# The last group's expert layer computed densely, one expert at every ninth block of the sorted groups

### What does this kernel compute?

```python
x = x + gnn(layernorm(x), adj, adj, W1, W2, W3)      # three layers, relu between
tokens = layernorm(x)                                # x below is this sum of tokens
logits = tokens @ router_w.T
rw, re = top_k(softmax(logits), 2)
rw = rw / rw.sum(-1)
out = tokens
for e in range(8):
    h = gelu(tokens @ w1[e] + b1[e])                 # 128 -> 128
    y = h @ w2[e] + b2[e]                            # 128 -> 128
    out = out + combine[:, e] * y                    # combine: rw at the two chosen experts, else 0
x = x + out
```

### What was edited?

The last group is no longer sorted. Its 512 tokens go through all eight experts, each as one 128x512 up product, one gelu, a bias product and four down products, and are added to a running sum with a gate that is zero for the experts not chosen. Expert e's up product stands ahead of block 9 + 9e, its down products two blocks later. The sum is stored with one direct DMA. Only 15 groups are sorted, and only partly filled last slots are listed, so that the number of blocks falls from 92 to 87. The second list comes behind block 8.

```diff
-    BLOCKS = TOKENS // P + PAIRS
-    SLOTS = TOKENS // P + 2
+    SORTED = GROUPS - 1
+    BLOCKS = SORTED * T // P + PAIRS - 1
+    SLOTS = SORTED * T // P + 2
     NOWHERE = PAIRS * SLOTS - 1
+    RECIPROCAL_BITS = 20
+    RECIPROCAL = -(-(1 << RECIPROCAL_BITS) // SLOTS)
...
-    SURE = TOKENS // P - (PAIRS - 1)
+    SURE = SORTED * T // P - (PAIRS - 1)
...
-    LIST_BEHIND = 12
+    LIST_BEHIND = 8
+    DENSE_FROM = 9
+    DENSE_EVERY = 9
+    DENSE_DOWN = 2
     FILLS = ((0, PAIRS // 2), (PAIRS // 2, PAIRS))
     FILLS_AT_ONCE = 2
-    FILL_BEHIND = 14
+    FILL_BEHIND = 12
...
+        def dense_at(j, behind):
+
+            e, off = divmod(j - behind - DENSE_FROM, DENSE_EVERY)
+            return e if 0 <= e < E and off == 0 else None
...
-                    for group in range(GROUPS - ROW_BUFS, GROUPS):
+                    for group in range(SORTED - ROW_BUFS, SORTED):
...
+                if j == BLOCKS - 2:
+                    sp.wait_ge(dense_added, E)
+                    sp.dma_start(out[(GROUPS - 1) * T:GROUPS * T].rearrange("(p b) f -> p b f", b=B),
+                                 dense_sum[:]).then_inc(dense_stored, DONE)
...
-            power(GROUPS - 2)
+            power(SORTED - 1)
             store_block(1)
-            residual(GROUPS - 1)
-            token_ids(GROUPS - 1)
-            place_rows(GROUPS - 2)
+            place_rows(SORTED - 1)
             store_block(2)
             power(GROUPS - 1)
-            store_block(3)
-            place_rows(GROUPS - 1)
-            for j in range(4, BLOCKS):
+            for j in range(3, BLOCKS):
                 store_block(j)
...
+            def gate():
+
+                links = [0]
+
+                def link(instruction):
+                    links[0] += 1
+                    instruction.then_inc(gate_link, 1)
+                    dve.wait_ge(gate_link, links[0])
+
+                dve.wait_ge(logits_product, GROUPS)
...
+                nc.vector.tensor_tensor(gap[:], best[:, :, 1], best[:, :, 0], ALU.subtract).then_inc(gap_done, 1)
...
+                dve.wait_ge(second_done, GROUPS)
+                link(nc.vector.tensor_scalar(pair_sum[:], second[:], 1.0, GUARD, ALU.add, ALU.max))
+                link(nc.vector.reciprocal(first_gate[:], pair_sum[:]))
+                link(nc.vector.tensor_tensor(second_gate[:], second[:], first_gate[:], ALU.mult))
+                nc.vector.tensor_tensor(gates_of[0][:], gates_of[0][:],
+                                        first_gate[:].unsqueeze(2).to_broadcast([P, B, E]), ALU.mult)
+                link(nc.vector.tensor_tensor(gates_of[1][:], gates_of[1][:],
+                                             second_gate[:].unsqueeze(2).to_broadcast([P, B, E]), ALU.mult))
+                nc.vector.tensor_tensor(gates[:], gates_of[0][:], gates_of[1][:], ALU.add).then_inc(gates_done, 1)
...
+            def dense_base():
+                dve.wait_ge(xhat2_done, GROUPS)
+                nc.vector.tensor_tensor(dense_sum[:], x1[:], rows[(GROUPS - 1) % ROW_BUFS][:, :, 0:F],
+                                        ALU.add).then_inc(dense_base_done, 1)
+
+            def dense_add(e):
+                dve.wait_ge(dense_y_product, e + 1)
+                if e == 0:
+                    dve.wait_ge(gates_done, 1)
+                    dve.wait_ge(dense_base_done, 1)
+                else:
+                    dve.wait_ge(dense_added, e)
+                for b in range(B):
+                    last = nc.vector.scalar_tensor_tensor(
+                        dense_sum[:, b, :], dense_y_ps[:, b * F:(b + 1) * F], gates[:, b, e:e + 1],
+                        dense_sum[:, b, :], ALU.mult, ALU.add)
+                last.then_inc(dense_added, 1)
...
-                dve.wait_ge(ends_moved, (EARLY_GROUPS, GROUPS)[i])
+                dve.wait_ge(ends_moved, (EARLY_GROUPS, SORTED)[i])
...
+                    nc.vector.scalar_tensor_tensor(partly[:], rounded[:], -ROUND, ends[:], ALU.add,
+                                                   ALU.is_lt).then_inc(begins_left, 1)
+                    dve.wait_ge(begins_left, 2)
+                    nc.vector.tensor_scalar(lengths[1][:, PAD + PAIRS:], partly[:], float(P), None, ALU.mult)
+                    nc.vector.scalar_tensor_tensor(class_ends[1][:, PAIRS:], partly[:], float(P),
+                                                   begins[1][:, PAIRS:2 * PAIRS], ALU.mult, ALU.add)
...
-            choose(GROUPS - 2)
+            choose(SORTED - 1)
             block_weigh(1)
             second_norm(GROUPS - 1)
             block_weigh(2)
             block_weigh(3)
-            weigh(GROUPS - 2)
-            find_places(GROUPS - 2)
+            weigh(SORTED - 1)
+            find_places(SORTED - 1)
+            list_rest()
             block_weigh(4)
-            list_rest()
-            block_weigh(5)
-            choose(GROUPS - 1)
-            block_weigh(6)
-            block_weigh(7)
-            weigh(GROUPS - 1)
-            find_places(GROUPS - 1)
-            block_weigh(8)
             list_ends(1)
             list_sums(1, 0, 2)
-            block_weigh(9)
+            block_weigh(5)
             list_sums(1, 2, 4)
-            block_weigh(10)
+            block_weigh(6)
             list_sums(1, 4, 6)
-            block_weigh(11)
+            block_weigh(7)
             list_rows(1)
-            for j in range(12, BLOCKS):
+            for j in range(8, BLOCKS):
+                if j == LIST_BEHIND + 1:
+                    list_out(1)
+                    dense_base()
+                    gate()
+                if dense_at(j, DENSE_DOWN) is not None:
+                    dense_add(dense_at(j, DENSE_DOWN))
                 block_weigh(j)
-                if j == LIST_BEHIND:
-                    list_out(1)
...
+            def dense_hidden(e):
+                act.wait_ge(dense_hid_product, e + 1)
+                if e == 0:
+                    act.wait_ge(up_loaded, 2 * DONE)
+                if e >= 2:
+                    act.wait_ge(dense_y_product, e - 1)
+                nc.scalar.activation(dense_hid[e % 2][:], dense_hid_ps[:], ACT.Gelu,
+                                     bias=b1_sb[:, e:e + 1]).then_inc(dense_hid_ready, 1)
...
+                if dense_at(j, 0) is not None:
+                    dense_hidden(dense_at(j, 0))
...
+            def dense_up(e):
+                if e == 0:
+                    pe.wait_ge(up_loaded, 2 * DONE)
+                    pe.wait_ge(xt_ready, GROUPS)
+                else:
+                    pe.wait_ge(dense_hid_ready, e)
+                nc.tensor.matmul(dense_hid_ps[:], up_sb[:, e * P:(e + 1) * P], xt[:], start=True,
+                                 stop=True).then_inc(dense_hid_product, 1)
+
+            def dense_down(e):
+                pair, t = next((q, place) for q, both in enumerate(PAIR_EXPERTS)
+                               for place in range(TOP) if both[place] == e)
+                if e == 0:
+                    pe.wait_ge(x1_done, GROUPS)
+                    pe.wait_ge(list_ready, 2)
+                else:
+                    pe.wait_ge(dense_added, e)
+                nc.tensor.matmul(dense_y_ps[:].rearrange("p (b f) -> p b f", b=B), ones[:],
+                                 b2_sb[:, pair, t * F:(t + 1) * F].unsqueeze(1).to_broadcast([P, B, F]),
+                                 start=True, stop=False, skip_group_check=True)
+                pe.wait_ge(dense_hid_ready, e + 1)
+                for b in range(B):
+                    last = nc.tensor.matmul(dense_y_ps[:, b * F:(b + 1) * F], dense_hid[e % 2][:, b * P:(b + 1) * P],
+                                            down_sb[:, pair, t * F:(t + 1) * F], start=False, stop=True,
+                                            skip_group_check=True)
+                last.then_inc(dense_y_product, 1)
...
+                    if dense_at(j, DENSE_DOWN) is not None:
+                        dense_down(dense_at(j, DENSE_DOWN))
+                    if dense_at(j, 0) is not None:
+                        dense_up(dense_at(j, 0))
...
-            rank_tokens(GROUPS - 2)
+            rank_tokens(SORTED - 1)
             run_blocks(3, 4)
             turn(GROUPS - 1)
             run_blocks(4, 5)
             route(GROUPS - 1)
-            run_blocks(5, 8)
-            rank_tokens(GROUPS - 1)
-            run_blocks(8, BLOCKS)
+            run_blocks(5, BLOCKS)
```

More of the change, by code:

```diff
@@ L17, in gnn_moe_kernel @@
     pair_b2: bass.AP,
+    up: bass.AP,
+    b1: bass.AP,
     out: bass.AP,
@@ L48, in gnn_moe_kernel @@
     PAIRS = E * (E - 1) // 2
+    PAIR_EXPERTS = [(i, j) for i in range(E) for j in range(i + 1, E)]
     TOKENS = GROUPS * T
-    BLOCKS = TOKENS // P + PAIRS
-    SLOTS = TOKENS // P + 2
+    SORTED = GROUPS - 1
+    BLOCKS = SORTED * T // P + PAIRS - 1
+    SLOTS = SORTED * T // P + 2
     NOWHERE = PAIRS * SLOTS - 1
+    RECIPROCAL_BITS = 20
+    RECIPROCAL = -(-(1 << RECIPROCAL_BITS) // SLOTS)
     EARLY_GROUPS = 13
@@ L119, in gnn_moe_kernel @@
```

(57 more changed lines are left out.)

### What does the profiler show before the change?

The page is one execution under the profiler, slowest core; times in us unless marked ns, Lnnn a source line. Parts: engine busy times, 40 slices in busy tenths (PEclk is TensorE's granted clock), DMA queues, the critical chain, the costliest instruction groups (busy, mean ns, idle before and its releaser), DMA issues.

```text
span 421.5 us, 9341 instructions
## 1 busy us (share of the span) xinstructions
PE 375.6 (89%) x2738; PEld 343.5 (81%) x2738; DVE 239.2 (57%) x1096; ACT 214.6 (51%) x518; POOL 245.8 (58%) x341
## 2 busy tenths in 40 slices
PE   5599999999999999999999999877668899999960
PEld 5488989989999999999999998766557898898950
DVE  1615367577477567567567558588435365555540
ACT  2245445445455455455455453545336576677730
POOL 5172146556556556556546535567777577777771
PEclk9999999999999999999999999999989899999995
DMA  6038002012012112112111102867898899888820
GB/s 209 3 94 287 2 26 77 27 51 77 35 43 77 38 40 76 39 41 75 39 38 52 38 15 64 240 180 227 227 325 245 249 264 274 240 235 243 235 52 0
DMA packets 44159, 50.57 MB, mean 120 GB/s; under 512 B 7002, under 2 KB 38684, under 8 KB 44107
## 3 DMA queue, kind: packets, MB, share of 16 engines
q1 hardware_dynamic: 36078, 35.38, 30.4%
q0 software_dynamic: 6016, 12.74, 8.4%
q10 hardware_dynamic: 2016, 1.86, 1.3%
HBM read 33.32 MB, written 18.45 MB: 123 GB/s over the span
## 4 chain that ended last, share of the span: by engine, by line
PE 71%; SPq 8%; DVE 5%; issue 5%; POOL 3%; DMA 3%; ACT 2%; ACTq 1%; POOLq 0%; DVEq 0%
PE chain_ps L954 13%; PE pair_ps L906 8%; PE pair_ps L907 7%; PE pair_ps L908 7%; PE pair_ps L934 7%; PE pair_ps L1017 4%; PE h_ps L1004 4%; PE ax_ps L915 3%; SPq L352 3%; PE route_ps L975 3%; DMA block_rows<-sorted_rows 3%; PE h_ps L924 2%; SPq L347 2%; PE h_ps L925 2%; PE h_ps L926 2%
## 5 line engine op out<-in xcount | busy, mean ns | idle before, releaser
L498 POOL DMA_INDIRECT out_dram<-block_out,block_rows x92 | 89.7, 975 | 31.5 <-issue 22.2
L489 POOL DMA_INDIRECT sorted_rows<-rows,dest x64 | 62.7, 979 | 69.3 <-DVE dest L645 54.7
L838 ACT ACTIVATE h_t<-pair_ps 128x512 f32<-128x512 f32 x64 | 38.3, 598 | 87.6 <-PE pair_ps L908 87.6
L954 PE MATMUL chain_ps<-w_sb,h_t 128*128 128x128 f32 x512 | 67.5, 275 | 0.0
L954 PEld LDWEIGHTS chain_ps<-w_sb,h_t 128*128 128x128 f32 x512 | 64.7, 191 | 3.0
L862 ACT ACTIVATE block_hid<-h_ps,block_up 128x128 f32<-128x128 f32 x184 | 57.6, 365 | 16.1 <-PE h_ps L1004 15.0
L722 DVE SCALAR_TENSOR_TENSOR block_sum<-pair_ps,block_rows 128x128 f32<-128x128 f32 x92 | 32.2, 350 | 53.3 <-PE pair_ps L1017 51.2
L906 PE MATMUL pair_ps<-ah_hi,w_hi 128*128 128x512 f32 x128 | 55.9, 437 | 4.0 <-DVE a_lo L551 3.3
L1017 PE MATMUL pair_ps<-down_sb,block_hid 128*128 x368 | 58.9, 283 | 0.0
L1004 PE MATMUL h_ps<-block_xt,block_up 128*128 128x128 f32 x368 | 58.2, 282 | 0.0
L907 PE MATMUL pair_ps<-ah_lo,w_hi 128*128 128x512 f32 x128 | 51.3, 401 | 0.0
(11 more groups left out here) (136 smaller groups left out, 696.6 us busy)
## 6 DMA issues: line engine op xcount, KB each, us to landing
block_rows<-sorted_rows SPq DMA_DIRECT2D x92, 130.0 KB, 3.1
block_up<-in_pair_up SPq DMA_DIRECT2D x92, 129.0 KB
x_sb<-in_x SPq DMA_DIRECT2D x16, 256.0 KB, 3.0
down_sb<-in_pair_down SPq DMA_DIRECT2D x1, 3584.0 KB, 12.5
sorted_rows<-empty_rows SPq DMA_DIRECT2D x15, 130.0 KB, 4.5
sorted_rows<-empty_rows ACTq DMA_DIRECT2D x14, 130.0 KB
out_dram<-block_out,block_rows POOLq DMA_INDIRECT x92, 3.4
sorted_rows<-rows,dest POOLq DMA_INDIRECT x64
```

The source lines that it names most:

```text
L489: nc.gpsimd.indirect_dma_start(out=sorted_rows, out_offset=bass.IndirectOffsetOnAxis(ap=dest[group % 2][:, b:b + 1], axis=0), in_=rows[r][ ...
L498: nc.gpsimd.indirect_dma_start(out=out, out_offset=bass.IndirectOffsetOnAxis(ap=block_rows[r][:, ID_AT:ID_AT + 1].bitcast(u32), axis=0), i ...
L838: nc.scalar.activation(h2_t[:, j, :], pair_ps[j % 2][:], ACT.Relu).then_inc(h2_ready, 1)
L954: last = nc.tensor.matmul(chain_ps[:, b * F:(b + 1) * F], h2_t[:, j, b * P:(b + 1) * P], w3_sb[:, j, :], start=(j == 0 and b == 0), stop=( ...
```

### How long did it take before?

| | |
|---|---|
| time, median of 3 (lowest to highest) | 423.71 us (422.46 to 423.98) |
| profiled execution: its time, its span | 423.21 us, 421.5 us |
| TensorE busy | 375.6 us (89%) |
| GpSimd busy | 245.8 us (58%) |
| VectorE, ScalarE busy | 239.2 us (57%), 214.6 us (51%) |
| indirect stores of the blocks, L498 | 92, 89.7 us busy, 975 ns each |
| indirect placements of sorted rows, L489 | 64, 62.7 us busy, 979 ns each |
| mean granted TensorE clock | 0.976 |

### Did it help?

Run time went down by 1.2%.

The changed kernel takes 418.83 us (median; 417.74 to 419.88) against 423.85 us for the kernel before in the same comparison. The ratio is 0.9876, with a 95% interval of 0.9842 to 0.9909: faster by 1.2%. The profiled execution has a span of 416.0 us, 5.5 us less than the 421.5 before.

The account below looks back on a forecast made before the run. GpSimd's pace was taken as the bound: store 3 at about 297 us plus 83 steps (106 us) put the last store at about 403, 9 us earlier; 1 to 2 us idle left 8 gained: 415.5 us, range 410.5 to 420.5.

Parts of the forecast that it names:

- GpSimd sets the end, at 1.276 us a store: Block stage: GpSimd's own pace, 0.97 us busy plus 0.30 issue a step, sets the end, with only 3.5 us idle before.
- Nine DMAs fewer, 11.5 us: GpSimd after 283 us: five stores and four placements fewer, each counted at 1.276 us, 11.5 us in all.
- The power of the last group waits until about 295.5 us: GpSimd behind store 2: waits for VectorE's gate until 295.5 us, against 289.06 before, so store 3 starts at about 297.
- 1 to 2 us of idle time: GpSimd from store 3 on: idle time left beyond its own pace, which cuts the 9 us gain to 8.
- the prediction's own sum: GpSimd's stores: store 3 at about 297 us plus 83 steps of 106 us, last store at about 403, less idle.
- TensorE's last block ends around 398 us, just ahead of GpSimd: End of the block stage: TensorE gains 5.6 us of blocks, gets 18.4 us of experts, partly while short of blocks.
- The price of an expert: TensorE: eight f32 products of 0.264 us with the bias, about 2.3 us an expert, 18.4 us for eight.
- The opposing case of the prediction: TensorE's nine blocks and an expert, 12.4 us against GpSimd's 11.5; no dense work in idle time, last block 415.4, about 427 us.
- The second list comes some 8 us earlier: Stretch where TensorE is short of blocks: list some 8 us earlier, two or three experts fall there, last block around 398 us.

### Why the prediction came out right in the time and wrong in several of its terms

**The main cause of the gain.** GpSimd has five stores fewer behind the point where SyncE has issued its last fills of empty rows, from which on it loads a block every 1.1 us. With the experts' work left out, the kernel took 414.09 us (ratio 0.9753), and its last store started at 402.11 us, 9.92 us before that of the kernel before (412.03). Two things make up nearly all of this. 59 blocks were loaded from that point (328.57 us) on before, and 54 in the kernel without the experts (325.62 us): five stores of 1.276 us are 6.4 us, and the start is 2.95 us earlier, together 9.3 us. The first part was checked by putting it back: five spare indirect DMAs of GpSimd late in that kernel brought it to 420.18 us (ratio 0.9894), 6.0 us of the 6.4 expected. The 2.95 us are read from the traces and were not isolated.

**What the dense experts cost.** They take 4.85 us of that back: the last store starts at 406.96 us with them and at 402.11 us without, in time 0.9876 against 0.9753 of the kernel before. It is TensorE's time, mostly if not wholly. With all their products cut to 8 columns, and the gelus and additions kept whole, the kernel took 415.06 us (0.9762). The mechanism is in the chain of waits: nine blocks and an expert take TensorE 12.3 us, while nine stores take GpSimd 11.55 us. So some 0.75 us is lost at each of the five experts behind 332 us, 3.8 us by this sum. In the timelines GpSimd's waits behind 332 us, without the 0.30 us before each DMA, come to 6.0 us with the experts and 0.9 us without; up to 332 us they are alike (5.1 and 5.3 us). The last wait of this kind ends at 391.57 us, behind the last expert. The twelve steps from there to the last store are GpSimd's own pace.

**"GpSimd sets the end, at 1.276 us a store": right of the kernel before, and of the changed one only for its last twelve steps.** The step was 1.283 us. But from the fourth block's store on (289.30 us) GpSimd waited 11.2 us for finished blocks beyond its own pace; in the kernel before it was 3.5 us from 297.50 us on.

**"Nine DMAs fewer, 11.5 us": the term that was mis-sized.** It counted every DMA alike. Four spare indirect DMAs put back where the last group's placements had stood left the time at 419.49 us (ratio 0.9885, the changed kernel's within the intervals). In the changed kernel GpSimd catches up with TensorE at 310 us anyway, and then waits for blocks. Of the nine only the five late stores counted, 6.4 us.

**"The power of the last group waits until about 295.5 us": wrong by 7.4 us.** The power is GpSimd's exponential for the last group's router weights, which stands in its queue ahead of store 3, the fourth block's. It ran at 288.06 us, 1.84 us after GpSimd was free for it, since VectorE reached the gate much sooner. Store 3 started at 289.30 us instead of about 297, and the head start was waited away: the rest of the sum took 1 to 2 us of idle time, and there were 11.2. It is partly luck, then, that the forecast time (415.5 us, measured 418.83) held: by the prediction's own sum, store 3 at its true start alone would have given about 408 us, and the true waits alone about 425 us.

**"TensorE's last block ends around 398 us, just ahead of GpSimd": 5.5 us too early, and most of it lay in the starting point.** The forecast was that TensorE would end 4.6 us earlier than before, from 402.6 us, 9 us ahead of the last store. In fact it was only 4.5 us ahead. These are the last products of the kernel before and of the changed one, by TensorE's timeline:

```profile
406.87 0.71 PE L1017 MATMUL pair_ps<-down_sb,block_hid 128*128 x4
```
```profile
402.77 0.71 PE L1124 MATMUL pair_ps<-down_sb,block_hid 128*128 x4
```

So TensorE's end moved from 407.58 to 403.48 us, 4.1 us. The price of an expert was about right too, 2.3 us: 12.33 us for the period less nine blocks of 1.12 us. What the step left out is that GpSimd need not be held up at the end to lose time. It is held up behind each expert, and it can't make that up. The opposing case of the prediction, in which 12.4 us of TensorE stand against 11.5 us of GpSimd, described this rightly; its 427 us came from letting none of the dense work fall into waiting.

**"The second list comes some 8 us earlier" and ends TensorE's shortage of blocks: the list did, the shortage didn't.** The two lines are VectorE writing the second list, in the kernel before and in the changed one:

```profile
297.56 0.27 DVE L714 CAST listed<-chain_ps 1x128 uint32<-1x128 f32 x1
```
```profile
286.60 0.27 DVE L813 CAST listed<-chain_ps 1x128 uint32<-1x128 f32 x1
```

It was ready 11 us earlier, but the load of block 25, the first of that list, started at 301.74 us against 304.77 before, and that of the first block behind the fills at 325.32 us against 328.57: some 3 us. Neither load waited for the list: SyncE loads a block's up weights only when the block eight before it is through its gelu. In the changed kernel's trace it is the fills that slow the blocks down in between. ScalarE issues two of them behind each block from 292.19 us on, and its gelus come every 2.1 us meanwhile (291.34 to 301.89 us, five steps); SyncE's loads of up weights wait 6.0 us for these gelus. Then come SyncE's own fills, at 2.7 us or more a block, and at 324 us a wait of 1.1 us for the last ones to land. This is read from the traces. The run in which ScalarE issued all fills (420.38 us, ratio 0.9903) only moved the delay from one queue to the other, so what the fills cost in all stays open.

**On the spacing of the experts.** Moving all eight to blocks 18 to 32, where TensorE was short of blocks, took 421.41 us (0.9921). GpSimd then started 13 stores in 30 us and could not catch up. With an expert at every ninth block, GpSimd is held up by about 0.75 us at a time instead.

### What carries over to other kernels?

When two engines run at nearly the same pace (here 1.12 us of TensorE and 1.28 us of GpSimd a block), a saving on the slower one counts only behind the last point at which the faster of them was short of work: count the steps from there, and the moment at which that point passes, not the steps of the whole stage. Before work is moved from the engine that sets the end to its partner, compare the two over one period of the new pattern (12.3 against 11.55 us here), since the rest of the gain is lost period by period. Filling one engine's gap is no gain if the engine behind it, which can't catch up, gets its input later.

### What did the runs show of the hardware that was not expected?

The time of an indirect DMA on GpSimd doesn't depend on the size of its rows here. A placement of 128 rows of 1040 bytes is busy 0.96 us and a store of 128 rows of 512 bytes 0.98 us, each with 0.30 us before the next, while the data land 2.7 and 3.3 us after the issue. The Trainium skill says on its page "DMA: Bandwidth & Descriptors", in the section "SWDGE vs HWDGE vs iDMA", that a GpSimd core computes the descriptors of such a DMA in software; the traces agree in so far as every such DMA keeps GpSimd busy for 0.96 to 0.98 us, and twice the bytes cost it nothing more.

In the profiled executions the dense work also kept TensorE's clock up. Without it, TensorE waited 1.96 us for VectorE's gates at 289 us, and the granted clock fell to its lower level (1.2 instead of 2.4 GHz) for a while. The timeline of TensorE in that kernel shows it in the same four products, 1.06 us instead of 0.61:

```profile
291.28 0.28 PE L1120 MATMUL pair_ps<-b_sb,ones 128*128 x1 [1.96 <-DVE block_out L826]
...
292.06 0.61 PE L1111 MATMUL h_ps<-block_xt,block_up 128*128 128x128 f32 x4
...
293.66 1.06 PE L1111 MATMUL h_ps<-block_xt,block_up 128*128 128x128 f32 x4
```

Its windows, then those of the changed kernel (busy us of PE, granted clock, DMA share, GB/s):

```profile
290.00:300.00 10.00, 7.58 (x48) 0.83 0.82 244
...
320.00:330.00 10.00, 7.55 (x49) 0.83 0.75 219
```
```profile
290.00:300.00 10.00, 7.38 (x59) 1.00 0.86 244
...
320.00:330.00 10.00, 7.58 (x59) 1.00 0.77 213
```

In the kernel before the clock was 0.83 from 310 to 320 us and 0.84 from 330 to 340 us; in the changed kernel it stayed at 1.00 from 280 us until TensorE's last blocks at 403 us. The Trainium skill says on its page "TensorE: Matmul & The Clock Gate", in the section "What's actually happening", that activity releases the throttle. These runs agree: the clock fell after waits and came back with work. How much time this returned was not measured by itself.
